# Cross-attention with layer norm: the last batches' v, products and outputs are reordered

### What does this kernel compute?

```python
def cross_attention(emb, latent, Wq, bq, Wk, bk, Wv, bv, gamma, beta):
    q = einsum('bte,ef->btf', emb, Wq) + bq
    k = einsum('bml,le->bme', latent, Wk) + bk
    v = einsum('bml,le->bme', latent, Wv) + bv
    w = einsum('bte,bme->btm', q, k) / sqrt(E)
    w = softmax(w, axis=1)                  # over t
    x = einsum('btm,bme->bte', w, v) + emb
    mu, var = mean(x, -1), var(x, -1)
    return (x - mu) * rsqrt(var + 1e-6) * gamma + beta
```

### What does the change do?

In step 14 the v of batch 14 is made as well as that of 13, in a bank of its own (`cg_ps`). In step 15 the v of batch 15 is made, then the four products of batch 14, and only then the scores of batch 15. VectorE and ScalarE follow that order: residuals and squares of batch 14 stand ahead of the last softmax. Batch 13 gets two units on GpSimd instead of three, two on VectorE, and all four squares on ScalarE. The outputs of batches 14 and 15 lie in `wqT` and `wq_nat`, weights that nothing reads by then. The diff, cut to its core:

```diff
@@
-        return {B - 2: 1, B - 1: 2}.get(b, 3)
+        return {B - 3: 2, B - 2: 1, B - 1: 2}.get(b, 3)
@@ def squares(b)
-        return RJ if b >= B - 2 else 3
+        return RJ if b >= B - 3 else 3
@@
+        late_out = (wqT[:].rearrange("p c f q -> p c (f q)"), wq_nat[:])
@@
         def nth_v(b):
-            return {B - 2: B, B - 1: B - 1}.get(b, b + 1)
+            return {B - 3: B - 1, B - 2: B - 2}.get(b, b + 1)
 
         def v_bank(b):
-            return cg_ps if b == B - 1 else a_ps
+            return cg_ps if b >= B - 2 else a_ps
+
+        def out_buf(b):
+            return {B - 2: late_out[0], B - 1: late_out[1]}.get(b, obuf[:, b % ORING])
@@ TensorE, context_v(b)
-                if 0 < b < B - 1:
+                if b == B - 1:
+                    pe.wait_ge(v_low, nth_v(b - 1))
+                elif b == B - 2:
+                    pe.wait_ge(g_copied, EC * PAIRS)
+                elif b > 0:
                     pe.wait_ge(y_done, RJ * (b - 1) + 3)
@@ TensorE, product(b, j)
                 if b == B - 1:
                     if j >= 2:
                         pe.wait_ge(y_done, RJ * (b - 1) + j - 1)
+                elif j == 0 and b == B - 2:
+                    pe.wait_ge(y_done, RJ * (b - 1) + 3)
@@ TensorE, loop over s
-                if s == B - 1:
+                if s == B - 2:
                     context_v(s)
-                context_v(s - 1)
+                if s < B - 1:
+                    context_v(s - 1)
+                else:
+                    context_v(s)
+                    for j in range(RJ):
+                        product(s - 1, j)
                 scores(s, (s + 3) // 2 if s % 2 == 1 and (s + 3) // 2 < PAIRS else None)
-            for b in (B - 2, B - 1):
-                for j in range(RJ):
-                    product(b, j)
+            for j in range(RJ):
+                product(B - 1, j)
@@ ScalarE, after the loop
+            square(B - 2, 0)
+            square(B - 2, 1)
+            v_to_high(B - 1)
+            square(B - 2, 2)
+            square(B - 2, 3)
             exponential(B - 1)
             normalise(B - 3, 0)
             probs_to_high(B - 1)
             normalise(B - 3, 1)
-            normalise(B - 3, 2)
-            for b in (B - 2, B - 1):
-                for j in range(RJ):
-                    square(b, j)
             normalise(B - 2, 0)
+            for j in range(RJ):
+                square(B - 1, j)
@@ VectorE, residual(b, j)
-                    if b >= ORING:
+                    if ORING <= b < B - 2:
                         dve.wait_ge(stored[b % ORING], 16 * (b // ORING))
@@ VectorE, loop over s
-                if s == B - 1:
+                if s == B - 2:
                     copy_v(s)
-                copy_v(s - 1)
-                statistics(y)
-                if s == B - 1:
-                    v_to_low(s)
-                v_to_low(s - 1)
+                if s < B - 1:
+                    copy_v(s - 1)
+                    statistics(y)
+                    if s == B - 2:
+                        v_to_low(s)
+                    v_to_low(s - 1)
@@ VectorE, after the loop
-            softmax_bias(B - 1)
             residual(B - 2, 0)
-            center(B - 3, RJ - 1, B - 2)
-            softmax_scale(B - 1)
             residual(B - 2, 1)
-            probs_to_low(B - 1)
+            copy_v(B - 1)
             residual(B - 2, 2)
             residual(B - 2, 3)
-            rescale(B - 3, RJ - 1)
+            means(B - 3)
+            v_to_low(B - 1)
+            softmax_bias(B - 1)
+            center(B - 3, 2, centers_before(B - 3) + 1)
+            softmax_scale(B - 1)
+            center(B - 3, 3, centers_before(B - 3) + 2)
+            probs_to_low(B - 1)
+            rescale(B - 3, 2)
+            rescale(B - 3, 3)
+            means(B - 2)
             for j in range(RJ):
                 residual(B - 1, j)
-            means(B - 2)
             for j in range(1, RJ):
                 center(B - 2, j, centers_before(B - 2) + j)
@@ GpSimd, last steps
-            for s in range(2, B + 1):
+            for s in range(2, B):
...
+            finish_statistics(B - 2)
+            times_gamma(B - 3)
+            plus_beta(B - 3, 0, 1)
+            plus_beta(B - 3, 1, 2)
+            times_gamma(B - 2)
             finish_statistics(B - 1)
-            times_gamma(B - 2)
             plus_beta(B - 2, 0, 1)
```

More of the change, by code:

```diff
@@ L150, in cross_attention @@
         neg_mean = sb("neg_mean", [P, 2, RJ])
-        mean = sb("mean", [P, 2, RJ])
+        mean = sb("mean", [P, 3, RJ])
         rstd = sb("rstd", [P, 2, RJ])
@@ L168, in centre_buf @@
         def centre_buf(b):
-            return xbuf[:, b % XRING] if squares(b) == RJ else obuf[:, b % ORING]
+            return xbuf[:, b % XRING] if squares(b) == RJ else out_buf(b)
         def y_bank(b, j):
@@ L309, in _ @@
                     sp.wait_ge(last_out[b - B + 2][j], 1)
-                    sp.dma_start(out[b].rearrange("(p j) e -> p j e", j=RJ)[:, j], obuf[:, b % ORING, j])\
+                    sp.dma_start(out[b].rearrange("(p j) e -> p j e", j=RJ)[:, j], out_buf(b)[:, j])\
                         .then_inc(last_stored, 16)
@@ L530, in v_to_high @@
                 if b >= 2:
-                    act.wait_ge(pv_done, RJ * (b - 1) if b < B - 1 else RJ * (B - 2))
+                    act.wait_ge(pv_done, RJ * (b - 1))
                 act.activation(v_part[:, b % 2, HIGH], v_bank(b)[0:M, :], ACT.Copy).then_inc(v_high, 1)
@@ L538, in square @@
                     act.wait_ge(var_ready, var_parts_before(b - 1))
-                junk = dot_junk if b == B - 1 else square_junk
-                act.activation(junk[:, j], obuf[:, b % ORING, j, :], ACT.Square, scale=-float(E),
+                junk = dot_junk if b == B - 2 else square_junk
+                act.activation(junk[:, j], out_buf(b)[:, j, :], ACT.Square, scale=-float(E),
                                bias=y_sum[:, b % 2, j:j + 1], accum_out=square_sum[:, b % 2, j:j + 1])\
@@ L545, in normalise @@
                 act.wait_ge(shift_done, b + 1)
-                act.activation(obuf[:, b % ORING, j, :], obuf[:, b % ORING, j, :], ACT.Identity,
+                act.activation(out_buf(b)[:, j, :], out_buf(b)[:, j, :], ACT.Identity,
                                bias=shift[:, b % 2, j:j + 1], scale=rstd[:, b % 2, j:j + 1]).then_inc(norm_done, 1)
@@ L609, in _ @@
                     square(y, 0)
-                if s == B - 1:
+                if s == B - 2:
                     v_to_high(s)
-                v_to_high(s - 1)
+                if s < B - 1:
+                    v_to_high(s - 1)
                 if s == 1:
@@ L623, in _ @@
                 if y >= 0:
-                    square(y, 1)
-                    square(y, 2)
+                    for j in range(1, squares(y)):
+                        square(y, j)
+            square(B - 2, 0)
[3 more added lines that the diff above has]
+            square(B - 2, 3)
             exponential(B - 1)
@@ L639, in _ @@
                 act.wait_ge(centered, centers_before(B - 1) + j + 1)
-                act.activation(obuf[:, (B - 1) % ORING, j, :], centre_buf(B - 1)[:, j, :], ACT.Copy,
+                act.activation(out_buf(B - 1)[:, j, :], centre_buf(B - 1)[:, j, :], ACT.Copy,
                                scale=rstd[:, (B - 1) % 2, j:j + 1]).then_inc(norm_done, 1)
@@ L737, in residual @@
                         dve.wait_ge(shift_done, b - 1)
-                dve.scalar_tensor_tensor(obuf[:, b % ORING, j, :], y_bank(b, j), back_y[:, g:g + 1], xbuf[:, b % XRING, j, :],
+                dve.scalar_tensor_tensor(out_buf(b)[:, j, :], y_bank(b, j), back_y[:, g:g + 1], xbuf[:, b % XRING, j, :],
                                          ALU.mult, ALU.add, accum_out=y_sum[:, b % 2, j:j + 1]).then_inc(y_done, 1)
@@ L756, in center @@
                 if squares(b) == RJ:
-                    dve.wait_ge(mean_done, RJ * (b - B + 3))
+                    dve.wait_ge(mean_done, RJ * (b - B + 4))
                     by = mean[:, B - 1 - b, j:j + 1]
@@ L762, in center @@
                 assert centers_before(b) < nth <= centers_before(b + 1)
-                dve.scalar_tensor_tensor(centre_buf(b)[:, j, :], obuf[:, b % ORING, j, :], by, gamma_ps[:],
+                dve.scalar_tensor_tensor(centre_buf(b)[:, j, :], out_buf(b)[:, j, :], by, gamma_ps[:],
                                          ALU.subtract, ALU.mult).then_inc(centered, 1)
@@ L770, in rescale @@
                     dve.wait_ge(squares_done, squares_before(b + 1))
-                done = dve.scalar_tensor_tensor(obuf[:, b % ORING, j, :], centre_buf(b)[:, j, :],
+                done = dve.scalar_tensor_tensor(out_buf(b)[:, j, :], centre_buf(b)[:, j, :],
                                                 rstd[:, b % 2, j:j + 1], beta_ps[:], ALU.mult, ALU.add)
@@ L964, in times_gamma @@
                     pool.wait_ge(norm_done, units_before(b) + j + 1)
```

(6 more changed lines are left out.)

### Where does the old version spend its time?

One profiled execution on the slowest core, in us unless ns is written; L12 is line 12 of the kernel. 1 busy time (PEld: TensorE's weight loads), 2 busy tenths in 40 slices (PEclk: granted clock), 3 DMA queues, 4 the chain that ended last, 5 costly groups with the idle time before them and its releaser, 6 DMA issues. The chain is left out here.

```text
span 209.5 us, 3310 instructions
## 1 busy us (share of the span) xinstructions
PE 185.2 (88%) x1003; PEld 117.6 (56%) x1003; DVE 166.2 (79%) x413; ACT 161.7 (77%) x334; POOL 143.1 (68%) x164
## 2 busy tenths in 40 slices
PE   6999989898999999999999999999999979995000
PEld 6899575455655666556565656565656545632000
DVE  0599965979989896969796979697969696988991
ACT  2656596687889798979897989798979787869720
POOL 1000000438977987898789878987898989899991
PEclk9999999999999999999999999999999999999855
DMA  6999991050316463646464545454555440404096
GB/s 210 294 385 296 244 365 41 0 202 0 145 58 228 172 252 155 228 172 225 178 227 175 228 175 213 188 221 181 202 202 211 191 200 3 200 2 202 0 371 230
DMA packets 9277, 39.14 MB, mean 187 GB/s; under 512 B 812, under 2 KB 2732, under 8 KB 5420
## 3 DMA queue, kind: packets, MB, share of 16 engines
q1 hardware_dynamic: 9260, 38.93, 51.5%
HBM read 22.15 MB, written 16.78 MB: 186 GB/s over the span
## 5 line engine op out<-in xcount | busy, mean ns | idle before, releaser
L965 POOL TENSOR_TENSOR obuf<-obuf,gamma_all 128x512 f32<-128x512 f32 x43 | 54.2, 1275 | 10.3 <-ACT obuf L546 10.1
L413 PE MATMUL s_ps<-xT,gT 128*120 128x512 f32 x128 | 58.5, 592 | 0.0
L970 POOL TENSOR_TENSOR obuf<-obuf,beta_all 128x512 f32<-128x512 f32 (+1 forms) x29 | 52.1, 1797 | 0.1
L513 ACT ACTIVATE xT<-xT_ps 128x512 f32<-128x512 f32 x64 | 34.6, 596 | 8.0 <-PE xT_ps L380 7.5
L380 PEld LDWEIGHTS xT_ps<-ident,xbuf 128*128 128x128 f32 x256 | 29.8, 140 | 12.0 <-issue 8.0
L413 PEld LDWEIGHTS s_ps<-xT,gT 128*120 128x120 f32 x128 | 22.9, 183 | 22.4 <-issue 19.5
L546 ACT ACTIVATE obuf<-obuf,shift,rstd 128x512 f32<-128x512 f32 x43 | 33.6, 820 | 1.2 <-POOL shift L997 1.2
L380 PE MATMUL xT_ps<-ident,xbuf 128*128 128x128 f32 x256 | 33.3, 273 | 0.9 <-ACT xT L513 0.9
L540 ACT ACTIVATE square_junk<-obuf,y_sum 128x512 f32<-128x512 f32 x46 | 32.9, 718 | 0.0
L399 PE MATMUL b_ps<-v_part,prob_part 120*128 120x512 f16 x90 | 24.3, 379 | 1.1 <-DVE obuf L738 1.1
L399 PE MATMUL a_ps<-v_part,prob_part 120*128 120x512 f16 x90 | 24.4, 379 | 0.9 <-DVE obuf L738 0.9
(11 more groups left out here) (147 smaller groups left out, 275.9 us busy)
## 6 DMA issues: line engine op xcount, KB each, us to landing
xbuf<-in_x SPq DMA_DIRECT2D x16, 1024.0 KB, 4.9
out<-obuf SPq DMA_DIRECT2D x14, 1024.0 KB, 3.9
out<-obuf SPq DMA_DIRECT2D x8, 256.0 KB, 3.2
ctx_nat<-in_ctx SPq DMA_DIRECT2D x4, 480.0 KB, 15.2
wq_nat<-in_L_xattn_Wq SPq DMA_DIRECT2D x2, 512.0 KB, 4.9
wk_nat<-in_L_xattn_Wk SPq DMA_DIRECT2D x1, 512.0 KB, 3.6
wv<-in_L_xattn_Wv SPq DMA_DIRECT2D x1, 512.0 KB, 11.4
bk_all<-in_L_xattn_bk SPq DMA_DIRECT2D x1, 256.0 KB, 7.9
```

The source lines that it names most:

```text
L413: mm = pe.matmul(s_ps[0:M, :], gT[:, b // 2 % 2, e, b % 2 * M:(b % 2 + 1) * M], xT[:, e, :], start=(e == 0), stop=(e == EC - 1))
L513: act.activation(xT[:, e, :].rearrange("p (j q) -> p j q", q=P), xT_ps[e % 2][:], ACT.Copy)\
L965: pool.tensor_tensor(obuf[:, b % ORING, j, :], obuf[:, b % ORING, j, :], gamma_all[:], ALU.mult)\
L970: pool.tensor_tensor(obuf[:, b % ORING, first:end, :], obuf[:, b % ORING, first:end, :], beta_all[:].unsqueeze(1).broadcast_to([P, end - f ...
```

### What were the times without the change?

| | |
|---|---|
| time, median of 3 runs | 211.57 us (211.44 to 211.72) |
| profiled execution, span | 209.5 us |
| TensorE (PE) busy | 185.2 us, 88% |
| VectorE (DVE) busy | 166.2 us, 79% |
| ScalarE (ACT) busy | 161.7 us, 77% |
| GpSimd (POOL) busy | 143.1 us, 68% |
| wait before the last batch's products, for the low half of its probabilities | 1.9 us |

### What did the forecast say?

TensorE was taken to set the pace up to the last scores, then the last softmax and VectorE's nearly gapless work. Scores 1.4 us later were offset by the removed store wait and earlier residuals and means: 211.45 us, range 211.0 to 212.9.

### Did it help?

New time over old: 1.0065, so slower.

| | before | after |
|---|---|---|
| time, median | 211.44 us (210.88 to 211.72, 7 runs) | 212.70 us (211.91 to 213.52, 7 runs) |
| ratio to before | | 1.0065, 95% interval 1.0046 to 1.0084 |
| profiled execution, span | 209.5 us | 210.6 us |
| TensorE (PE) busy | 185.2 us | 186.3 us |
| VectorE (DVE) busy | 166.2 us | 167.1 us |

The account below looks back on a forecast made before the run.

Parts of the forecast that it names:

- the case that the prediction named as the strongest against it: Last four products: TensorE idles 4.2 us, clock halves, 1.3 us each, about 212.8 us; slower by over 0.2% given 0.33.
- the spacing of the last four products: TensorE after the last softmax: products 0.65 us apart, with 1.3 us only in the slower case.
- The sum without the clock: Last steps to the end: later scores against removed waits and earlier residuals; the time stays at 211.45 us.
- the last scores end 1.4 us later: TensorE, last step: one v leaves (1.3 us), four products come in ahead of the scores (4 x 0.65).
- the maximum starts at 187.6: VectorE, last softmax: its maximum moves from 186.19 to about 187.6, behind the later scores.
- the missing store wait: VectorE before the last residuals: the 0.59 us wait, taken as the output buffer's store, is removed by the new arrays.
- two residuals made earlier: VectorE: all four residuals of the last but one batch done by the low half's end; before, two were left.
- The extra v in step 14: TensorE, last but one step: 1.31 us of v fills a 1.07 us hole; the last step starts about 0.1 us later.
- From the maximum to the end of the low half: VectorE, last softmax: 4.3 us before; now ends at about 191.75, as a residual no longer delays it.
- The two rescales and four means: VectorE between the low half and the last residuals: 1.35 and 0.34 us, so those residuals start at 193.4.

### Why was the prediction wrong?

The forecast was 211.45 us, no change, in a range of 211.0 to 212.9. The kernel takes 212.70 us, slower by 0.65%. That lies in the range, but on the side of the case that the prediction named as the strongest against it (212.8 us).

- **The main cause is TensorE's clock.** The change puts the products of batch 14 ahead of the last scores. So nothing is left for TensorE while the last softmax runs: it waits 4.58 us before the last batch's products, 1.86 before the change. The granted clock fell from 1.00 to 0.50 (2.4 to 1.2 GHz) as these products began, and they stood 1.22, 1.28 and 1.14 us apart instead of 0.65. VectorE then waited 0.52 and 0.34 us between the last residuals. With 38 transposes whose results nothing reads in that wait and nothing else altered the kernel took 211.03 us, 1.0002 of the kernel before, where the unaltered one took 212.42 us on the same chip.
- **The step that failed** is the spacing of the last four products in the forecast's sum: it kept them at 0.65 us each, inside VectorE's pace of 0.67 us per residual, so the lower clock had no term in the sum. The prediction saw the idle stretch (4.2 us against 1.9) and the clock's fall 3.9 us after the last matmul, and left the halved clock as a less likely case. That case is what happened. The idle stretch was 4.58 us, and the slow products held up VectorE by 1.09 us in the trace (the centres of batch 14 came 13.37 us after the start of the last scores, and 12.28 us with the wait filled).
- **What a product costs at either clock.** A product of three matmuls stands 1.28 us from the next at 0.50 and 0.65 us at 1.00. The Trainium skill (TensorE: Matmul & The Clock Gate, "Wait — 56ns, not 53.3ns?") gives the start-to-start time of 512-column matmuls as 426.7 ns at 1.2 GHz and about 215.7 ns at 2.4 GHz. Three times these figures agree with the traces.
- **The sum without the clock held as a whole.** It said that the last scores end 1.4 us later, that the maximum starts at 187.6, and that the missing store wait and two residuals made earlier pay for that. The maximum started at 187.72, or 187.53 without the 0.19 us by which this execution was late before the change acts. The sum had the centres of batch 14 start 0.1 to 0.2 us sooner than before. With the wait filled they would start 0.10 us sooner: 12.28 us after the start of the last scores, which begin 1.33 us later, against 13.71 us before (196.27 - 182.56). The ratio to before, with the wait nearly filled, is 1.0002 (0.9978 to 1.0026). This is in part luck, as two errors inside it stand against each other (see the low half, below). No run has the new order without the weight arrays, so the two are priced only together.
- **The extra v in step 14 is nearly free**, as forecast: it fills a 1.07 us hole, and the scores of that step start at 172.42 instead of 172.19. Of these 0.23 us, 0.19 were there before the v (the last product ahead of it started at 169.18 instead of 168.99), so the v itself costs 0.04 us.
- **The wait of 0.59 us ahead of the first of the last residuals** was for the store of batch 12, which frees the output buffer, as assumed. With only the outputs of the last two batches moved to the weight arrays in the kernel before, that residual follows VectorE's rescale without a wait. The store was issued at 189.20 and landed 3.9 us later, by 193.1, where the residual starts. The profile had put the wait down to TensorE, though the product that this residual needs had ended 1.7 us before (190.61 + 0.82 = 191.43, against 193.14).
- **From the maximum to the end of the low half** VectorE took 4.40 us (187.72 to 192.12) and not the 4.15 of the sum (187.6 to 191.75). The two rescales and four means behind it took 1.57 us with the wait filled and not 1.69, and the scores came 0.07 us sooner than in the sum, which makes up for most of it. In the 4.40 us, 0.46 us of waiting stand ahead of the small operation behind the maximum, in each trace of the changed kernel's order; before, in the last batch, that operation followed the maximum within 0.11 us. The kernel before has the same 0.46 us once, earlier in the loop, so it isn't peculiar to the new order. Its cause stays open.

```profile
82.35 0.21 DVE L702 TENSOR_SCALAR s_neg<-s_max,c_key 120x1 f32<-120x1 f32 x1 [0.46 <-DVE s_max L696]
```

- **The unit moved to VectorE did not set the time of the changed kernel.** With its two rescales of batch 13 cut to 8 of 512 columns (nearly all of their output left out), it took 213.24 us, and the first of the last residuals waited 1.05 us for its product. That this kernel is 0.54 us slower than the changed one, and not equal to it, was not expected: in its trace the clock fell sooner, and all four products were slow. Why it fell sooner is open.

### What carries over to other kernels?

Work of TensorE that is pulled ahead of a serial stretch leaves a hole in it. Read the longest idle stretch that the new order leaves before the next matmuls, and price those matmuls at the lower clock if the trace shows the clock falling after a stretch of that length; if they feed the path that sets the end, keep some work in the hole. Here transposes with unused results gave the loss back; useful work was not tried. Where executions of a kernel spread more than they did, look at the clock in the last stretch, and at how late each profiled execution already was ahead of it, before the median is explained by the instruction order.

### What did the runs show of the hardware?

In these traces the clock's fall has no fixed distance from the last matmul. It fell 3.9 us after it in the kernel before (harmless, as TensorE had finished). It fell between 191 and 192 in the changed kernel with its two rescales of batch 13 cut short, where the last scores ended at 187.74 (184.14 + 3.60), and between 192 and 193 in the changed kernel itself, where they ended at 187.68. In the kernel before with only its last outputs moved to the weight arrays it fell in the middle of the products, after only 1.86 us of idle time. Two, three or all four products were slow, depending on where it fell and came back. Two profiles of the same changed kernel differ: the four products last 1.43, 1.49, 1.30 and 0.81 us in one and 1.28, 1.49, 1.45 and 0.82 us in the other. The Trainium skill (TensorE: Matmul & The Clock Gate, Part 1) says of the clock's rise behind a kernel's first matmuls that its moment varies between runs, as the monitor's window runs on and isn't reset when a kernel starts; that the fall varies in these traces fits it.

The varying clock also fits the spread of 1.6 us between the changed kernel's executions, but no run shows that it makes it. Late executions have another cause too: three profiled ones, at 213.50 us (24 transposes in the wait), 213.08 us (38 transposes) and 212.99 us (the weight arrays alone), came to their last scores 2.11, 1.70 and 2.03 us later than the profiles of the changed kernel and the kernel before that they are set against, and the granted clock was 1.00 up to there.

The one profile of the unaltered kernel before, with the same 1.86 us of idle time, keeps 1.00 through the products. Why it does, while the kernel with the weight arrays alone lost the clock there, stays open; one profile of each doesn't show how often either happens.
